# Zero rows of the expert tiles: two tiles per head pair over all 16 batches, or 34 per pair in the first

## The edit

In batch 0 the fills came 34 at a time behind the third swap of each pair. They now come two at a time there, in every batch, with the tile's number worked out from the loop's batch number. 2 x 4 x 16 is 128; the 8 that are left go out in the last batch, two more per pair. The wait for the zeroed `filler` stands once, in the first pair of the first batch. The number of fills, their size, their queue and the wait at the end are as before.

```diff
+FILLS = TILES // (B * NP)
+LAST_FILLS = (TILES - B * NP * FILLS) // NP
+
+def tile_of(tiles, n):
+
+    return tiles[n] if isinstance(n, int) else tiles[bass.ds(n, 1)].rearrange("n p c -> (n p) c")
...
+        xs_tiles = xs.rearrange("(n p) c -> n p c", p=P)
...
                     swap_next(2)
-                    if first:
+                    if first and p == 0:
 
                         sp.wait_ge(filler_ready, 1)
-                        for n in range(p * TILES // NP, (p + 1) * TILES // NP):
-                            sp.dma_start(xs[n * P:(n + 1) * P, :], filler[:]).then_inc(xs_filled, 16)
+                    for n in range(FILLS):
+                        sp.dma_start(tile_of(xs_tiles, b * NP * FILLS + p * FILLS + n),
+                                     filler[:]).then_inc(xs_filled, 16)
+                    if last:
+                        for n in range(B * NP * FILLS + p * LAST_FILLS, B * NP * FILLS + (p + 1) * LAST_FILLS):
+                            sp.dma_start(tile_of(xs_tiles, n), filler[:]).then_inc(xs_filled, 16)
                     if p == 3 and not first:
                         sp.wait_ge(xn2_ready, b)
```

## The program it belongs to

```python
x = x + layernorm(attention(layernorm(x)))        # causal, rope on q and k, softmax, Wo
x = x + layernorm(ffn(layernorm(x)))
# ffn: shared = (silu(xf @ w1.T) * (xf @ w2.T)) @ w3.T
#      routed = sum over the 2 best experts of gate * expert(xf)
```

## Baseline

| | before |
|---|---|
| median of 3 runs | 2447.71 us (2446.22 to 2450.04) |
| profiled execution, its own time | 2446.93 us |
| its span in the trace | 2445.4 us |
| TensorE busy | 2253.8 us (92%) |
| VectorE / ScalarE / GpSimd busy | 1430.2 / 1444.1 / 944.8 us |
| SyncE's and the other hardware queues: moved, share of 16 DMA engines | 175.45 MB, 25.5% |
| fills `expert_rows<-filler` | 136 of 128 KB, 1.9 us median to landing |
| swaps `wq_in<-rope_s` | 384 of 128 KB, 2.4 us median to landing |

### One profiled run, no edit

How to read it: one execution, slowest core, us unless ns; L and a number is a source line. 1 busy time by engine, 2 the same in 40 slices (tenths; PEclk the granted TensorE clock), 3 DMA queues, 4 the chain that set the end, 5 groups by cost and what they waited for, 6 DMA issues and landing times. The chain is left out here.

```text
span 2445.4 us, 46810 instructions
## 1 busy us (share of the span) xinstructions
PE 2253.8 (92%) x13826; PEld 1932.1 (79%) x13827; DVE 1430.2 (58%) x3456; ACT 1444.1 (59%) x3613; POOL 944.8 (39%) x987
## 2 busy tenths in 40 slices
PE   5779999999999999999999859699999999899996
PEld 4668888888888888888888747588878888788885
DVE  5457777677677767776766637433334444356664
ACT  4557777777777777777777733333345555444443
POOL 3234444444444444444443300666400000166673
PEclk9889999999999999999999979999999999999998
DMA  5632222222222222222222221644233333345553
GB/s 158 218 114 74 54 59 64 73 56 56 69 73 56 56 73 59 58 59 74 54 56 61 52 89 35 207 159 148 82 100 103 103 103 103 115 126 144 136 154 76
DMA packets 180645, 226.45 MB, mean 93 GB/s; under 512 B 20081, under 2 KB 141426, under 8 KB 180594
## 3 DMA queue, kind: packets, MB, share of 16 engines
q1 hardware_dynamic: 157554, 175.45, 25.5%
q0 software_dynamic: 23040, 50.35, 7.9%
HBM read 89.93 MB, written 85.46 MB: 72 GB/s over the span
## 5 line engine op out<-in xcount | busy, mean ns | idle before, releaser
L871 POOL TENSOR_TENSOR kq<-roped,kq 128x512 fp32r<-128x512 f32 x192 | 247.4, 1289 | 383.3 <-ACT kq L491 383.3
L985 PE MATMUL sh_h_ps<-sh_xT,shared_w_split 128*128 128x512 f32 x1536 | 381.5, 399 | 6.3 <-DVE sh_xT L1043 6.0
L865 POOL TENSOR_TENSOR roped<-rope_c,wq_in 128x512 f32<-128x512 f32 x192 | 248.0, 1292 | 279.2 <-DMA wq_in<-rope_s 228.3
L343 PE MATMUL s_ps<-kq 128*128 128x512 f32 (+3 forms) x1536 | 328.7, 337 | 28.0 <-POOL kq L871 28.0
L985 PEld LDWEIGHTS sh_h_ps<-sh_xT,shared_w_split 128*128 128x128 f32 x1536 | 286.5, 192 | 68.2 <-issue 6.7
L659 DVE TENSOR_TENSOR pT<-t_ps,pT 128x512 fp32r<-128x512 f32 (+3 forms) x512 | 230.5, 481 | 152.5 <-ACT pT L491 151.5
L498 ACT ACTIVATE probs<-s_ps,neg_max 128x512 f32<-128x512 f32 (+3 forms) x512 | 268.3, 533 | 85.9 <-DVE neg_max L665 83.4
L369 PEld LDWEIGHTS o_ps<-pT,v_split 128*128 128x128 f32 x1536 | 245.2, 190 | 53.1 <-DVE pT L659 17.3
L343 PEld LDWEIGHTS s_ps<-kq 128*128 128x128 f32 x1536 | 240.0, 193 | 52.5 <-issue 37.2
L369 PE MATMUL o_ps<-pT,v_split 128*128 128x512 f32 (+3 forms) x1536 | 269.4, 324 | 4.4 <-DVE pT L659 2.4
L491 ACT ACTIVATE pT<-t_ps 128x512 fp32r<-128x512 f32 (+3 forms) x512 | 202.0, 435 | 110.5 <-PE t_ps L355 108.9
(11 more groups left out here) (158 smaller groups left out, 3810.2 us busy)
## 6 DMA issues: line engine op xcount, KB each, us to landing
wq_in<-rope_s SPq DMA_DIRECT2D x384, 128.0 KB, 2.4
expert_rows<-filler SPq DMA_DIRECT2D x136, 128.0 KB, 1.9
e_x<-expert_rows SPq DMA_DIRECT2D x136, 128.0 KB, 2.0
expert_results<-e_y SPq DMA_DIRECT2D x136, 128.0 KB, 1.7
x_in<-_attn_hidden_states_dram SPq DMA_DIRECT2D x16, 512.0 KB, 3.9
x_res<-_attn_hidden_states_dram SPq DMA_DIRECT2D x16, 512.0 KB, 5.5
out_dram<-yn SPq DMA_DIRECT2D x16, 512.0 KB, 3.5
xn<-wkv_in SPq DMA_DIRECT2D x16, 512.0 KB, 3.5
```

The lines of the kernel that those rows point to most:

```text
L343: pe.matmul(bank[:, c0:c0 + keys], kq[:, p % 2, 1 + h, a, i * P:(i + 1) * P], kq[:, p % 2, 0, c, 0:keys], start=(n == 0), stop=False)
L865: pool.tensor_tensor(roped[:, r, :], rope_c[:, r, :], rope_swapped[:, r, :], ALU.add).then_inc(rope_sum, 1)
L871: pool.tensor_tensor(kq[:, parity, j, LO, :], roped[:, r, :], kq[:, parity, j, HI, :].bitcast(F32), ALU.subtract).then_inc(kq_lo, 1)
L985: mm = pe.matmul(bank[:], w[:, a, k, m * P:(m + 1) * P], xT[:, c, k, :], start=(n == 0), stop=(n == 3 * KC - 1))
```

## Measured

New time over old: 0.9871, so faster.

| | before | after |
|---|---|---|
| median | 2448.88 us (2446.22 to 2450.41, 4 runs) | 2415.64 us (2414.52 to 2421.92, 4 runs) |
| ratio after / before | | 0.9871, 95% interval 0.9851 to 0.989 |
| profiled execution, its own time | 2446.93 us | 2421.92 us |
| span in the trace | 2445.4 us | 2420.3 us |

The kernel is 33.2 us faster (2448.88 - 2415.64). PE is TensorE (PEld its weight loads), DVE VectorE, ACT ScalarE, POOL GpSimd.

A forecast was written before the change was run, and what follows sets the result against it. The prediction took TensorE to set the pace, held up through the rope swaps. From 2447.7 us it took off 25 and added 1 for leftovers, giving 2423.7 us; it predicted 2424 us, range 2415 to 2435.

The forecast's parts named there:

- The prediction's mechanism: First batch: fills between two pairs' swaps delay SyncE's next swap, so GpSimd, keys and queries, then TensorE wait; stalls reach 9.01 us.
- an issue takes longest when the queue is full: SyncE's fills in the first batch: an issue costs 451 ns in the median, up to 2037 ns with the queue full.
- The gain of 25 us: First batch and the recovery behind it: up to 25 us come back once the bursts of fills are spread.
- the excess of the first batch, 23.2 us: First batch: 107.1 us against 83.9 us for a steady loop batch, so 23.2 us excess, part of it lower clock.
- the case in which the gain is 30: First batch: having no earlier batch to finish, it may run shorter than a steady one; the gain then grows to 30 us.
- The 2 us of recovery behind it: Just behind the first batch: some 2 us more are lost in recovery and would come back.
- The fear that the clock stays low in this batch for its own reasons: First batch: if the clock stays low regardless of the change, the gain shrinks to some 14 us.
- The 1 us for what the two fills per pair cost: Every batch: two fills per pair, about 0.9 us of SyncE, should run in the gap; 1 us allowed for leftovers.
- the way to a slower kernel: Some 60 pairs: fills delay following swaps by 1 us each, adding 60 us against 25 saved, 2483 us; chance of slower 0.04.

## Review

### Why the prediction was right, and which term was too small

The main cause of the 33.2 us (2448.88 to 2415.64 us, ratio 0.9871, 0.9851 to 0.989) is the time that SyncE needs to issue: 34 fills behind a pair's third swap held it for 17.2 to 18.6 us, where the next pair's first swap was due after some 8 to 10 us. With 34 stores of an eighth of the size put back in the first batch, the kernel took 2447.13 us, as before the change.

The prediction's mechanism, that fills between two pairs' swaps make the keys and queries late, and TensorE with them, was right: GpSimd waited 14.07 us for a swap, and TensorE's stalls at the transposes, up to 9.01 us, are gone. The prediction left open what makes the burst long, and said in passing that an issue takes longest when the queue is full. That clause does not hold for the burst: 34 stores of 16 KB took 15.9 to 17.2 us, 34 of 128 KB 17.2 to 18.6 us. The longest issue, 2037 ns, was the second fill of the first burst, with little ahead of it (the first two fills took 2.66 us). Bytes do cost, but less: with each burst made one store of 4.4 MB the kernel took 2429.0 us; the first swaps behind a burst landed late, up to 7.7 us after their issue, and one load took 9.43 us to issue.

The gain of 25 us was too small by 8. The term at fault is the excess of the first batch, 23.2 us: it compared 107.1 us of the first batch with 83.9 us of a batch in the loop. The changed kernel does that very stretch in 78.2 us, so the excess was 29.0 us; the first batch has no earlier batch to finish (480 matmuls in the stretch, 529 in a batch of the loop). The prediction named this as the case in which the gain is 30, and could have taken it for the likeliest. With the term so small the measured time lies only 0.6 us inside the range of 2415 to 2435 us, and two of the four runs (2414.52 and 2414.8 us) lie below it: the mechanism was right, but that the range held the time was in part luck. The 2 us of recovery behind it were right: 26.9 us became 24.4. Of the 31.5 us in both, 23.7 are idle time and 7.8 are matmuls that ran at a granted clock of 0.90 and run at 1.00 now. The fear that the clock stays low in this batch for its own reasons came to nothing; it was low because of the stalls, since it was 0.88 again with the stores of 16 KB, where DMA was busy for only 0.26 of the time, and 1.00 with 17 fills per pair, where DMA was busy for 0.46 and TensorE hardly stalled.

The 1 us for what the two fills per pair cost is nothing that can be seen: thirteen batches of the loop take 1090.6 us with them and 1090.8 us without. They take 1.07 us of an 8.3 us gap. For the same reason the way to a slower kernel, swaps delayed by 1 us in some 60 pairs, did not come about. Even 17 fills per pair, in the first and the last batch, fit: 2416.56 us. So spreading to two per pair was more than was needed.

The rest, 33.2 against 31.5 us, is within what the runs differ by: the runs of the changed kernel span 7 us, and the tail of the last batch alone took 52.8 us in its profiled execution and 49.5 us in a kernel with the same fills there, against 47.6 us before.

### What to carry to other kernels

Work that no engine waits for is free only as long as it fits between two issues that somebody does wait for on the same sequencer: measure that gap in the timeline, count the issues in it by their start-to-start time, and only then the bytes. Where a stall is charged to an engine that had itself waited, follow the waits back to the queue. To price a stall in a first or last batch, compare with that batch's own work and not with the loop's, and count the slow clock behind it (here 7.8 of 31.5 us).

### What the runs showed of the hardware

In bursts of 34, a store from SyncE took 0.47 to 0.51 us with 16 KB and 0.51 to 0.55 us with 128 KB (the burst's time over 34); at 128 KB and 0.51 us that is 259 GB/s (131072 bytes / 506 ns). One store of 4352 KB landed in 15.5 us, about 288 GB/s with its start and its landing, and moved some 350 GB/s in the middle. So bursts of 128 KB were bound by their issue.

The Trainium skill, in "DMA: Bandwidth & Descriptors", section "Issuing engines are not separate DMA queues", says that the time on the sequencer to start a DMA is usually small beside the DMA itself. Here it was not small: 0.51 to 0.55 us per store is over a quarter of the 1.9 us that a fill took to land (median) and more than the 0.46 us that a tile took inside the big store (15.5 us / 34), and it set the time.
